# Layer 0 without a loop, step-size products in pairs, step sizes in two buffers

### What is the reference?

```python
def _light_s6(x, xproj_W, dt_W, dt_b, A_log, D):
    proj = x @ xproj_W                      # 48 + 8 + 8 columns
    dt_raw = proj[..., :DTRANK]
    b_st = proj[..., DTRANK:DTRANK + DSTATE]
    c_st = proj[..., DTRANK + DSTATE:]
    dt = jax.nn.silu(dt_raw @ dt_W + dt_b)  # the step sizes
    a = -jnp.exp(A_log)
    dA = jnp.exp(dt[..., None] * a)
    dBx = dt[..., None] * b_st[:, :, None, :] * x[..., None]
    # state = dA_t * state + dBx_t;  y_t = sum_n state * c_t
    ...
    return y + x * D
windows = _window_partition(x_proj, WS)     # WS = 2: four tokens
y_fwd = _light_s6(windows, fwd_xproj_W, fwd_dt_W, fwd_dt_b, fwd_A_log, fwd_D)
y_bwd = jnp.flip(_light_s6(jnp.flip(windows, 1), bwd_...), 1)
```

### Which lines change?

Four things change together. Every engine's iterations of layer 0 are written out one after the other. The step sizes have two buffers, chosen by the tile's parity, and the backward ones are made one iteration ahead, beside the forward ones. TensorE issues the products of both directions as a pair: the forward one reads rows 0 to 47 and the backward one rows 64 to 111, into two PSUM banks, then likewise the two bias products, for which the bias and the ones are laid out on both row ranges, with zeros below their two rows. The lists of steps are rearranged on all four engines; so are some of the steps of the preparation.

```diff
 
 
 PE_ORDER = """
-    dtb0 dtb1 dtb2 dtb3 yt0- yt1- yt2- z0 z1 z2 out0- conv0a conv1a out1- conv2a conv0b conv0c conv1c conv2c
-    xnt0+ xnt1+ xnth+ pw0 pw1 h2t0- h2t1- proj+ pw2 w10- w11- w12- w13- inx0+ inx1+ inx2+ w20- dtf0+ w21- dtf1+
-    dtf2+ dtf3+ bct+ xk0+ inx3+ inx4+ x1t0- x1t1- inx5+ xk1+ fg0- xk2+ v0- v1-
+    z0 z1 yt0- yt1- yt2- z2 conv0a out0- conv1a out1- conv2a conv0b conv0c conv1c conv2c xnt0+ xnt1+ h2t0- h2t1-
+    pw0 pw1 w10- w11- xnth+ pw2 w12- w13- proj+ inx0+ w20- dtf0+ dtb0+ inx1+ dtf1+ dtb1+ dtf2+ dtb2+ w21- inx2+
+    dtf3+ dtb3+ x1t0- inx3+ inx4+ xk0+ x1t1- bct+ inx5+ fg0- xk1+ xk2+ v0- v1-
 """.split()
 ACT_ORDER = """
-    dtb0 dtb1 dtb2 dtb3 exp1 exp2 ln1_std+ z0 z1 z2 exp3 ln1_norm+ exp4 ln2_std- exp5 conv0c conv1c conv2c xnt0+
-    exp6 xnt1+ ln2_norm- xnth+ exp7 pw0 pw1 exp8 h2t0- h2t1- proj+ exp9 pw2 w10- w11- exp10 w12- w13- exp11
-    inx0+ inx1+ inx2+ exp12 exp13 dtf0+ dtf1+ dtf2+ dtf3+ bct+ exp14 xk0+ inx3+ inx4+ x1t0- x1t1- inx5+ exp15
-    xk1+ fg0- xk2+ exp0+ v0- v1-
+    exp1 z0 z1 z2 exp2 ln1_std+ ln2_std- exp3 ln1_norm+ exp4 conv0c conv1c ln2_norm- exp5 conv2c exp6 xnt0+
+    xnt1+ h2t0- h2t1- exp7 pw0 pw1 w10- w11- exp8 exp9 xnth+ pw2 w12- w13- proj+ exp10 exp11 inx0+ dtf0+ dtb0+
+    inx1+ dtf1+ dtb1+ exp12 exp13 dtf2+ dtb2+ inx2+ dtf3+ dtb3+ exp14 x1t0- inx3+ inx4+ xk0+ x1t1- bct+ exp15
+    inx5+ fg0- xk1+ xk2+ exp0+ v0- v1-
 """.split()
 DVE_ORDER = """
-    st0 ln1_stats+ yt0- ln1_mean+ st1 yt1- st2 yt2- st3 st4 ln1_rstd+ st5 st6 ln1_shift+ out0- st7 st8 out1- st9
-    ln2_stats- ln2_mean- st10 st11 st12 st13 st14 ln2_rstd- st15 ln2_shift- st16 st17 st18 st19 st20 st21 st22
-    pw0 st23 st24 st25 pw1 st26 st27 st28 st29 pw2 st30 st31 st32 st33 st34 st35 w20- st36 st37 st38 st39 st40
-    w21- st41 st42 st43 st44 gd_mul+ gd_sum+ st45 fg0- st46 v0- st47 v1-
+    st0 ln1_stats+ yt0- yt1- yt2- st1 st2 st3 ln1_mean+ st4 out0- st5 out1- ln2_stats- ln2_mean- st6 ln1_rstd+
+    st7 ln2_rstd- ln1_shift+ st8 st9 st10 ln2_shift- st11 st12 st13 st14 st15 st16 st17 st18 st19 st20 st21 pw0
+    pw1 st22 st23 st24 st25 st26 st27 st28 st29 pw2 st30 st31 st32 w20- st33 st34 st35 st36 st37 st38 st39 w21-
+    st40 st41 st42 st43 st44 gd_mul+ gd_sum+ st45 st46 fg0- st47 v0- v1-
 """.split()
 POOL_ORDER = """
-    umb0 arg2 arg3 umb1 acc0 arg4 acc1 umb2 arg5 umb3 acc2 arg6 acc3 arg7 acc4 arg8 acc5 arg9 acc6 arg10 acc7
+    umb0 arg2 umb1 umb2 umb3 arg3 acc0 arg4 acc1 arg5 acc2 arg6 acc3 arg7 acc4 arg8 acc5 arg9 acc6 arg10 acc7
     arg11 acc8 arg12 acc9 arg13 acc10 arg14 acc11 arg15 acc12 arg0+ acc13 arg1+ umf0+ umf1+ umf2+ umf3+ acc14
     acc15
 """.split()
...
-        bias_row = sb("bias_row", [2, 2 * INNER + C], F32R)
+        bias_row = sb("bias_row", [64 + RANK, 2 * INNER + C], F32R)
         dtb_row = bias_row[:, 0:2 * INNER].rearrange("p (d c) -> p d c", d=2)
         b2_row = bias_row[:, 2 * INNER:]
-        two = sb("two", [2, P], F32R)
+        two = sb("two", [64 + RANK, P], F32R)
...
-        dt = sb("dt", [P, 2, T, INNER])
+        dt = sb("dt", [P, 2, 2, T, INNER])
...
-        def iterations(eng, body, after=2):
-
+        def iterations(body):
 
             body(-1, 1, "front")
             body(0, 0, "noback")
-            body(1, 1, "all")
-            with eng.Fori(0, (TILES - 2 - after) // 2) as j:
-                body(2 * j + 2, 0, "all")
-                body(2 * j + 3, 1, "all")
-            for k in range(TILES - after, TILES - 1):
+            for k in range(1, TILES - 1):
                 body(k, k % 2, "all")
             body(TILES - 1, 1, "tail")
             body(TILES, 0, "back")
...
                 elif step.startswith("dt"):
-                    d, t = "fb".index(step[2]), int(step[3])
-                    r0 = 64 * d
-                    if t == 0:
+                    t = int(step[3])
+                    if step == "dtf0":
                         pe.wait_ge(front_out, front_job(f, "proj"))
-                    pe.matmul(bank[:, 0:INNER], proj_sb[r0:r0 + RANK, t * P:(t + 1) * P],
-                              dt_w[r0:r0 + RANK, :], start=True, stop=False)
-                    mm = pe.matmul(bank[:, 0:INNER], two[:, :], dtb_row[:, d, :], start=False, stop=True)
+                    if step[2] == "f":
+                        return
+                    banks = [psF[front_bank(f, f"dt{d}{t}")] for d in "fb"]
+                    for d in range(2):
+                        r0 = 64 * d
+                        pe.matmul(banks[d][:, 0:INNER], proj_sb[r0:r0 + RANK, t * P:(t + 1) * P],
+                                  dt_w[r0:r0 + RANK, :], start=True, stop=False)
+                    for d in range(2):
+                        r0 = 64 * d
+                        mm = pe.matmul(banks[d][:, 0:INNER], two[r0:r0 + RANK, :], dtb_row[r0:r0 + RANK, d, :],
+                                       start=False, stop=True)
+                    mm.then_inc(front_full, 2)
+                    return
...
-                    if t == 0 and not (exact(f) and f == 0):
-                        act.wait_ge(u_mul, multiplied(f - 1, d, T - 1))
-                        act.wait_ge(arg_ok, CHAINS * (f - 1) + STATES * (d + 1))
-                    last = nc.scalar.activation(dt[:, d, t, :], bank[:, 0:INNER], ACT.Silu)
+                    if t == 0 and f > 1:
+                        act.wait_ge(u_mul, multiplied(f - 2, d, T - 1))
+                        act.wait_ge(arg_ok, CHAINS * (f - 2) + STATES * (d + 1))
+                    last = nc.scalar.activation(dt[:, par, d, t, :], bank[:, 0:INNER], ACT.Silu)
...
-                nc.gpsimd.tensor_tensor(u[:, d, t, :], dt[:, d, t, :], x_win[:, t, :], ALU.mult).then_inc(u_mul, 1)
-
-            def exponents(k, q):
+                nc.gpsimd.tensor_tensor(u[:, d, t, :], dt[:, par, d, t, :], x_win[:, t, :], ALU.mult).then_inc(u_mul, 1)
+
+            def exponents(k, q, par):
 
                 d, n = q // STATES, q % STATES
                 pool.wait_ge(front_out, front_job(k, f"dt{'fb'[d]}3"))
                 if not (exact(k) and k == 0 and q < RING):
                     pool.wait_ge(acc_ok, CHAINS * k + q - RING + 1)
                 for j in range(1, T):
-                    last = nc.gpsimd.tensor_tensor(dec[:, q % RING, j - 1, :], dt[:, d, token_of(d, j), :],
+                    last = nc.gpsimd.tensor_tensor(dec[:, q % RING, j - 1, :], dt[:, par, d, token_of(d, j), :],
                                                    rates[:, d, n, :], ALU.mult)
...
-        bias_raw = m["xb"][0:2, :, :].rearrange("p t c -> p (t c)")
+        bias_raw = m["xb"][0:66, :, :].rearrange("p t c -> p (t c)")
...
-                nc.gpsimd.memset(m["two"][:, :].bitcast(F32), 1.0)
+                nc.gpsimd.memset(m["two"][:, :].bitcast(F32), 0.0).then_inc(zeroed, 1)
+                nc.gpsimd.memset(m["bias_row"][:, :].bitcast(F32), 0.0).then_inc(zeroed, 1)
+                pool.wait_ge(zeroed, 2)
+                nc.gpsimd.memset(m["two"][0:2, :].bitcast(F32), 1.0).then_inc(zeroed, 1)
+                pool.wait_ge(zeroed, 3)
+                nc.gpsimd.memset(m["two"][64:66, :].bitcast(F32), 1.0).then_inc(zeroed, 1)
...
-                nc.vector.tensor_copy(m["bias_row"][:, :], bias_raw[:, :]).then_inc(split_done_dve, 1)
+                pairs = [(m["bias_row"][r0:r0 + 2, 0:n], bias_raw[r0:r0 + 2, 0:n], r0)
+                         for r0, n in ((0, 2 * INNER + C), (64, 2 * INNER))]
+                for row, raw, r0 in pairs:
+                    last = nc.vector.tensor_copy(row, raw)
+                last.then_inc(split_done_dve, 1)
```

More of the change, by code:

```diff
@@ L405, in body @@
                         sp.dma_start(v_d[g, :, 2 * i:2 * i + 2, :], v_st[:, i, :, :].bitcast(F32)).then_inc(v_stored, 16)
-            iterations(sp, body, after=4)
+            iterations(body)
             sp.wait_ge(res_stored, 16 * TILES)
@@ L566, in body @@
                         front(step, tile, 1 - par if at == 1 else par)
-            iterations(pe, body)
+            iterations(body)
         @block.scalar
@@ L704, in body, with multiply @@
                         front(step, tile, 1 - par if at == 1 else par)
-            iterations(act, body)
+            iterations(body)
         @block.gpsimd
         def _(pool):
-            def multiply(f, step):
+            def multiply(f, step, par):
                 d, t = "fb".index(step[2]), int(step[3])
@@ L745, in body @@
                     if step.startswith("um"):
-                        multiply(tile, step)
+                        multiply(tile, step, (1 - par) if at else par)
                     elif step.startswith("arg"):
-                        exponents(tile, int(step[3:]))
+                        exponents(tile, int(step[3:]), (1 - par) if at else par)
                     elif step.startswith("acc"):
@@ L752, in _ @@
             pool.wait_ge(rates_ok, 2)
-            iterations(pool, body)
+            iterations(body)
         @block.vector
@@ L918, in body @@
```

(30 more changed lines are left out.)

### What does the profiler show before the change?

The page is one execution under the profiler, slowest core; times in us unless marked ns, Lnnn a source line. Parts: engine busy times, 40 slices in busy tenths (PEclk is TensorE's granted clock), DMA queues, the critical chain, the costliest instruction groups (busy, mean ns, idle before and its releaser), DMA issues. The chain is left out here.

```text
span 4943.7 us, 86204 instructions
## 1 busy us (share of the span) xinstructions
PE 4622.1 (93%) x23360; PEld 3138.9 (63%) x23360; DVE 3995.8 (81%) x7541; ACT 3470.8 (70%) x5989; POOL 3658.9 (74%) x3473
## 2 busy tenths in 40 slices
PE   4899999999999999999999779999999999999998
PEld 2455555555555555555555457887888788878887
DVE  2988898898989898988989757777777777777775
ACT  3888888888888888888888635555555555555555
POOL 1988888888878788887878636666766667667666
PEclk7889899898989899888989879999999999999999
DMA  2011100111010101101110140003000300030000
GB/s 72 12 47 33 47 32 32 44 34 43 32 47 32 47 32 40 39 31 43 36 43 27 41 122 21 21 20 115 21 20 21 110 19 19 20 114 21 20 20 18
DMA packets 139332, 198.86 MB, mean 40 GB/s; under 512 B 18342, under 2 KB 106380, under 8 KB 138636
## 3 DMA queue, kind: packets, MB, share of 16 engines
q1 hardware_dynamic: 138892, 193.75, 12.4%
HBM read 114.02 MB, written 79.69 MB: 39 GB/s over the span
## 5 line engine op out<-in xcount | busy, mean ns | idle before, releaser
L1251 POOL TENSOR_TENSOR pl<-probs,ph 128x512 fp32r<-128x512 f32 x1024 | 1322.4, 1292 | 642.6 <-PE ps_o L1361 320.3
L727 POOL TENSOR_TENSOR dec<-dt,rates 128x384 f32<-128x384 f32 x1536 | 1496.4, 1003 | 136.5 <-ACT dt L622 100.8
L1454 ACT ACTIVATE ph<-ps_s 128x512 fp32r<-128x512 f32 x1024 | 613.2, 599 | 903.3 <-PE ps_s L1344 901.2
L1466 DVE TENSOR_REDUCE part_max<-ps_m 128x1 f32<-128x512 f32 x1024 | 688.1, 689 | 388.3 <-PE ps_m L1327 388.3
L1353 PE MATMUL ps_o<-ph,vh 128*128 128x512 f32 x2048 | 813.0, 397 | 13.6 <-ACT o_ch L1440 9.6
L1353 PE MATMUL ps_o<-ph,vl 128*128 128x512 f32 x2048 | 806.1, 394 | 0.0
L1495 DVE TENSOR_TENSOR ps_a<-probs,ps_a 128x512 f32<-128x512 f32 x992 | 681.7, 687 | 41.2 <-ACT probs L1456 35.4
L740 POOL TENSOR_TENSOR y_tok<-y_tok,dec 128x384 f32<-128x384 f32 x512 | 511.7, 999 | 271.6 <-DVE dec L888 235.4
L1361 PE MATMUL ps_o<-pl,vh 128*128 128x512 f32 x2048 | 635.1, 391 | 0.0
L1456 ACT ACTIVATE probs<-ps_s 128x512 f32<-128x512 f32 x1024 | 607.8, 594 | 0.0
L898 DVE SCALAR_TENSOR_TENSOR psS<-u,bc,psS 128x384 f32<-128x384 f32 x1024 | 595.0, 617 | 1.1
(11 more groups left out here) (161 smaller groups left out, 7884.0 us busy)
## 6 DMA issues: line engine op xcount, KB each, us to landing
values_d<-hid SPq DMA_DIRECT2D x64, 512.0 KB, 4.1
xf<-in_x_dram SPq DMA_DIRECT2D x128, 128.0 KB
xb<-in_x_dram SPq DMA_DIRECT2D x128, 128.0 KB
residual_d<-xb SPq DMA_DIRECT2D x32, 512.0 KB, 2.6
vh<-values_d SPq DMA_DIRECT2D x32, 512.0 KB, 7.1
vl<-values_d SPq DMA_DIRECT2D x32, 512.0 KB, 8.4
res<-residual_d SPq DMA_DIRECT2D x32, 512.0 KB, 3.3
out_dram<-res SPq DMA_DIRECT2D x128, 128.0 KB
```

The costliest lines, as they stand in the source:

```text
L727: last = nc.gpsimd.tensor_tensor(dec[:, q % RING, j - 1, :], dt[:, d, token_of(d, j), :], rates[:, d, n, :], ALU.mult)
L1251: nc.gpsimd.tensor_tensor(pl[:, m % DEPTH, :], probs[:, m % DEPTH, :], ph[:, m % DEPTH, :].bitcast(F32), ALU.subtract).then_inc(pl_ok, 1)
L1454: nc.scalar.activation(ph[:, m % DEPTH, :], ps_s[m % 2][:, :], ACT.Exp).then_inc(ph_ok, 1)
L1466: nc.vector.tensor_reduce(part_max[:, qt, kc:kc + 1], ps_m[r % 2][:, :], AX.X, ALU.max).then_inc(max_out, 1)
```

### What were the times without the change?

| what | value |
|---|---|
| median of 3 runs | 4944.52 us |
| the profiled execution, its own time | 4945.49 us |
| span of the profile | 4943.7 us |
| TensorE busy | 4622.1 us (93%) |
| VectorE busy | 3995.8 us (81%) |
| GpSimd busy | 3658.9 us (74%) |
| ScalarE busy | 3470.8 us (70%) |
| mean granted TensorE clock | 0.929 of full speed |

### What happened to the run time?

Run time went down by 4.0%.

The changed kernel took 4749.64 us (median of 4 runs, 4746.15 to 4753.34), the kernel before 4945.98 us beside it: ratio 0.9598, 95% interval 0.958 to 0.9617, 196 us faster. Its profiled execution has a span of 4747.8 us against 4943.7 us, a granted clock of 0.959 against 0.929.

What follows compares the result with a forecast made beforehand. No single engine was taken to fill layer 0's 85.0 us tile (TensorE 80.3, VectorE 76.2 busy). Gains of 1.2 + 3.8 + 0.4 = 5.4 us per tile, 162 us over 30 tiles, gave 4944 - 162 = 4782 us, range 4715 to 4860.

Steps and rivals of the forecast that it cites:

- The restart of the loop: Layer 0 loop: VectorE's "issue" wait, 23.4 us in 9 restarts, 1.2 us per tile, goes whole.
- the backward products would no longer wait for the old tile: Layer 0 tile border, two step-size buffers: 3.5 to 4 of VectorE's 5.3 us exponential wait gained; 3.8 in the sum.
- The products were to shrink: Step-size products on TensorE, layer 0: 12.2 us per tile, of which pairing removes up to half, 6 us.
- out of the way: TensorE in layer 0 falls to about 74.5 us per tile; less VectorE waiting for it, worth 0.4 us.
- the milder miss: Layer 0: pairs do not overlap and TensorE stays the limit at 82.3 us, giving 4863 us; no separate chance given.
- 74.5: TensorE's busy us per tile in layer 0 after pairing, forecast as about this, from 80.3.
- 126 the rest: Layer 0 terms besides the restart: 3.8 us per tile of exponential waits and 0.4 us of VectorE waiting for TensorE.
- Three table loads fewer per tile: ScalarE's new order in layer 0: three table changes fewer per tile, with no time of its own in the sum.
- VectorE's work unchanged: Layer 0: VectorE's work stays, busy 76.2 us per tile.
- Layer 1 unchanged: Layer 1, about 2080 us, stays.

### Why was the prediction right, and where its reasons were not?

The forecast was 4782 us, between 4715 and 4860; measured were 4749.64 us. Direction and range held. The time came 32 us below the forecast, and three steps of the reasoning missed: what the loop costs, why VectorE waits less, and what the pairs are worth.

The main cause is the pairing of the step-size products together with the new order of steps (and the two buffers that permit both): with the loop kept, pairs, two buffers and new order took the kernel from 4951.3 to 4790.8 us, 160 us. It takes both. With pairs, two buffers and no loop but the old order the kernel took 4859.2 us, no better than the 4850.0 us of the kernel before with only its loop written out; with the new order, two buffers and no loop but the products one after the other it took 4949.3 us, or 4969.7 us with one joint signal; with both it took 4749.6 us. The second cause is the loop, worth 100 us when it alone is written out (4951.3 to 4850.0 us) and 41 us when it is written out last (4790.8 to 4749.6 us).

- The restart of the loop was priced at 1.2 us per tile, 36 us over its 14 passes, from VectorE's own wait, 23.4 us in 9 restarts. In the kernel before this term measured 100 us, so there it was mis-sized. Of the 6.7 us that a pass lost, 5.2 us lay in the tile with the restart. At one restart TensorE, ScalarE, GpSimd and VectorE stood idle one behind the other, through the backward products, for 2.0, 2.8, 6.3 and then 2.3 and 2.5 us, while the granted clock was 0.50. Written out for TensorE alone the kernel gained 15 us, for VectorE alone 8 us, so neither of them carries the loss; that it is joint, and not that of one of the three others, is likely but was not shown. In the changed kernel, whose order has no step-size product behind the restart, putting the loop back cost 41 us, near the priced 36.
- With two buffers the backward products would no longer wait for the old tile, and this would gain 3.5 to 4 of the 5.3 us per tile that VectorE waits for exponentials. The gain was there, from 5.3 to 0.8 us. The reason failed. In the kernel before no such wait shows: ScalarE's waits at the step-size copies were ended by TensorE (136.6 of 137.9 us between 1000 and 2500 us, the rest is "issue"), none by GpSimd, which reads the old tile. They were not all at the tile's border either: 3.4 to 4.2 us per tile stood at the forward products in the middle of it. VectorE's wait was 3.9 us per tile with only the loop written out, 4.2 us with buffers and pairs added in the old order, 4.4 us with buffers and new order but no pairs, and 0.8 us with all of them. What went with both is that the exponentials no longer stand behind eight copies (two of them now stand between the pairs), and that TensorE finishes each pair before ScalarE asks for it (ScalarE's wait for products fell from 6.0 to 0.1 us per tile). The buffer is what permits the backward products to be made one iteration ahead; no run had it alone.
- The products were to shrink from 12.2 by up to 6 us per tile: measured 6.3 us in two tiles of the trace, right. The worth of this was set at 0.4 us per tile, TensorE going "out of the way". That step failed most: with the products one after the other the changed kernel is 200 us slower. TensorE's busy time over a tile was read, and there it has room (76.8 of 85.8 us), but between the first step-size product and the exponentials behind the last, where ScalarE alternates with TensorE, it has almost none (21.07 of 21.74 us). That stage took 14.5 us with pairs, 18.5 us without them at full clock, and 21.8 us where the granted clock also fell in it (these two with the joint signal), which it did in three of four tiles and in none with pairs. The tile was 78.5 us with pairs and 84.0 to 86.0 us without. For the same reason the milder miss named in the forecast, 4863 us if pairs did not overlap, was 86 to 107 us too low.
- TensorE came out at 69.5 us busy per tile, not 74.5 (80.3 less 6 is 74.3): the granted clock rose as well, from 0.90 to 0.96, which the forecast left out, and the projection products fell from a mean of 586 to 492 ns.
- Three table loads fewer per tile: 15.0 before and 12.0 after, counted in the traces. VectorE's work unchanged: 76.3 and 76.0 us. Layer 1 unchanged within 3 us. These held.

That the sum came near is partly luck. Of the 162 us forecast, 36 were the loop and 126 the rest; counted with the loop last, 41 and 155 us were measured, counted with the loop first, 100 and 96 us. But the 126 us were put down to a buffer and to a wait for the old tile, and neither gave them. Had the pairs not overlapped, the forecast still had 81 us to gain (4944 - 4863); measured were 3 us lost, or 18 us with the joint signal, against the kernel before on the same chip.

### What carries over to other kernels?

An engine with room over a tile can be the limit in one stage of it: measure from the first to the last step of the chain in the timeline, look at the granted clock in it, and price a saving by what that stage becomes. A restart that all engines share can cost more than one engine's wait shows (here 7 us per pass against 2.6): compare the tiles with and without a restart. Writing out one engine's program tells little, since the others still stop. When two parts of a change are taken out one at a time, try both orders: the loop was worth 100 us in the one and 41 us in the other. And when work is moved out of a place, see what the engine will do there next: the old order left TensorE waiting 3.9 us for GpSimd where the moved products had been.

### What did the runs show of the hardware?

- At each of 9 passes of the loop of the kernel before TensorE stood 2.2 us and VectorE 2.6 us (19.4 and 23.4 us in all) with nothing to wait for but the issue. The Trainium skill, page "Runtime: NRT & Kernel Launch", section "Instruction fetch mechanics", says that a branch whose target is not in the fetched window stalls the engine while it is fetched, and that writing out is preferred for that; the traces agree in that the waits are gone in the written-out kernel, though no row shows the fetch itself.
- The pairing on rows 0 to 47 and 64 to 111 is a real overlap also for products of 48 rows into two banks: at full clock a pair with its biases took from 1498.59 to 1499.68 us, 1.1 us, and the same four products apart from 1535.37 to 1537.83 us, 2.5 us.
- At a restart, after a gap of 1.98 us on TensorE, the granted clock of the kernel before was 0.50 (1.2 GHz) and not full (2.4 GHz) for a time:

```profile
1464.00:1476.00 12.00, 11.24 (x24) 5.63 (x25) 8.32 (x22) 7.12 (x11) 6.46 (x7) 0.50 0.35 130
1524.00:1532.00 8.00, 8.00 (x27) 4.48 (x26) 8.00 (x16) 4.92 (x8) 7.84 (x9) 0.97 0.00 0
```

In the second stretch the same product took 0.91 us (at 1528.60 us), in the first 1.65 us (at 1466.60 us). The gap is not needed for it: in the next tile, which has no restart, the clock fell too, with TensorE busy throughout the 12 us ahead, first at other products and then at the 48-row step-size products:

```profile
1540.00:1552.00 12.00, 12.00 (x44) 6.47 (x43) 9.83 (x21) 9.77 (x20) 9.06 (x10) 1.00 0.18 47
1552.00:1556.00 4.00, 3.34 (x13) 2.52 (x13) 3.83 (x13) 2.98 (x4) 3.40 (x4) 0.50 0.72 271
```

So which of the two made it fall at the restart is open.
- The MLP's bias product, now over 112 rows instead of 2, went from a mean of 379 to 470 ns for the same 256 columns, four times per tile, so about 0.36 us. That the rows make it longer is not shown: one bias product over 384 columns took 0.44 us at full clock over 2 rows (before) and over 112 rows (products one after the other).
